# Denominators from in-place merges: accumulating transfers between neighbouring steps, and twelve places for the weights

## The chip, the cores and the metric

The program runs on one core of a Trainium2 chip. The metric is the device time of one execution in microseconds, lower is better. Every time below is of the kernel before the change.

## The reference

The input x has 4 sequences of 2048 tokens with 512 features. It is normalised per token; what counts here is the attention over it, 16 heads of 32 features:

```python
xn = _layernorm(x, axis=-1)
q, k, v = jnp.split(xn @ w_qkv, 3, axis=-1)       # then (B, 16, S, 32)
q, k = _spectral_filter(q, mask), _spectral_filter(k, mask)
scores = jnp.einsum('bhqd,bhkd->bhqk', q, k) / math.sqrt(dh)
attn = jax.nn.softmax(scores, axis=-1)
out = jnp.einsum('bhqk,bhkd->bhqd', attn, v)       # then @ w_out + b_out
```

A mixture-of-experts branch on the same normalised rows (a gate over 8 experts, capacity 100, one shared expert matrix) and x itself are added to the result.

## The kernel before, in words

Four parts follow each other: `project` makes q, k and v of all tokens and writes them to HBM, `route` does the expert branch, `attend` the attention, `finish_rows` the last projection. Only `attend` is changed.

`attend` goes through 64 units. A unit is one chunk of 512 queries for a quad of four heads; four units in a row (c = 0 to 3) share a quad's keys and values, and there are 16 quads. In a unit the 2048 keys are taken in 16 steps of 128. For each step and head TensorE makes a 128x512 block of scores in one of three PSUM banks `ex` (S in the order below), ScalarE takes its exponential into `probs` (line 1173), and TensorE multiplies the four blocks of a step by v into `o_ps` (V, `sums`, one step behind, line 1228). The scores have the row maximum subtracted already: two extra rows of `q_exp` carry it, in a high and a low half. The maxima of a unit are found one unit ahead: 32 groups of two matmuls each into one of two banks `mx` (G, `max_group`, line 846), each reduced by VectorE (line 1074). After the last group of a unit VectorE takes the row maxima, TensorE transposes them (T, `turn_rows`, line 1204, once per unit), VectorE splits them, and SP copies them into the two rows of `q_exp` (line 970).

The denominators are sums of the weights over all keys. The weights of a step are a tile of 128 x 2048 floats, and the tiles of a unit are added on three roads: GpSimd adds nine steps into `acc` (line 1124, eight adds); GpSimd issues transfers that copy step 0 to `dma_acc` (line 1115) and accumulate steps 3, 5, 8, 10 and 13 onto it (line 1117), each after the last has landed (`dma_added`); step 15 stays where it is. In the next unit `close` (C, line 1240) sums the three tiles over the keys by matmuls with a matrix of ones, three terms of four matmuls (each of two instructions). ScalarE reads the result (`read_d`, line 1150), SP spreads it over partitions (line 980), VectorE takes the reciprocal (`invert`, line 1051, ahead of group `INVERT_AT` of the maxima), SP stores it to HBM (line 982), waits for that to land and loads it four times, once per head (line 986), and GpSimd multiplies it onto the output (`divide`, line 1101).

`probs` has eight places of one step; step s uses place s mod 8. ScalarE waits, before the first exponential of a step, till the multiplication by v and the addition of the place's former step are done.

TensorE's work in a unit stands in a string, `ORDER`, that is read letter by letter: S, G, V, C, T as above. The first 24 G of a unit (less those already done; `EARLY` = 8) belong to the next unit, the last 8 to the one after it. The other engines run in the order of their own loops. SP's list (`unit`, line 988) is in order too: the loads of q_max, then in unit c = 2 head 0 of the next quad's k_max; after the output was read, the second half of K and V where c = 0; q_exp of the next unit; the denominators with their three groups of transfers; then, where c = 2, heads 1 and 2 of k_max, and where c = 3, `load_kv` for the first half of the next quad's K and V; then the rows of maxima of the next unit; then the store of the divided output.

Of the kernel before, what the change touches and what calls it, by code (L numbers as in the profile page):

```python
# [850 lines left out]
def attend(nc, g):  # L851
# [10 lines left out]
    RP = 8  # L862
# [5 lines left out]
    ON_DMA = [0, 3, 5, 8, 10, 13]  # L868
    ON_POOL = [s for s in range(LAST) if s not in ON_DMA]
    ADDS = len(ON_POOL) - 1  # L870
    INVERT_AT = 26
    DIVIDE_AT = 5
    READ_SUMS_AT = 6
    CLOSE_AT = 18
    READ_DENOMINATORS_AT = CLOSE_AT + 1
# [3 lines left out]
    ORDER = ("SSSGSGSSVSGSSGSVSSGSGSSVSGSSCGSGSVSSGGSSVGSSGSVGSGSSSGVSGSSSGSVSSSGSGVGSSSGSVGSSGSVV"  # L879
             "SSGSTSVSSGGSSSVGSGSVSSGGSSSVSG")  # L880
    assert [ORDER.count(k) for k in "SGVCT"] == [EXPS, GR, STEPS, 1, 1]

    def position(n):

        return n + (n >= CLOSE_AT)

    FREE_GR, FREE_PV, FREE_EX = 2 * GR, STEPS, EXB

    with ExitStack() as ctx:
# [12 lines left out]
        probs = sb("probs", [P, RP, HQ, CH], F32)  # L902
# [7 lines left out]
        dma_acc = sb("dma_acc", [P, 2, HQ, CH], F32)  # L910
# [25 lines left out]
        dma_added = sem("dma_added")  # L936
        dma_begun = sem("dma_begun")
# [10 lines left out]
        with nc.Block() as block:  # L948
# [142 lines left out]
            def _(pool):  # L1091
# [10 lines left out]

                def unit(v, v2, u, before):

                    pool.wait_ge(d_done, v + 1)
                    for s in range(LAST):
                        slot = (u * STEPS + s) % RP
                        if s in ON_DMA:
                            j = ON_DMA.index(s)
                            pool.wait_ge(p_ready, v * EXPS + (FREE_EX + HQ * (s + 1)))  # L1110
                            if j or before:
                                pool.wait_ge(dma_added, v * (16 * len(ON_DMA)) + 16 * j)
                            pool.sem_inc(dma_begun, 1)
                            if j == 0:
                                pool.dma_start(dma_acc[:, u, :, :], probs[:, slot, :, :]).then_inc(dma_added, 16)  # L1115
                            else:
                                pool.dma_start(dma_acc[:, u, :, :], probs[:, slot, :, :], accum_op=ALU.add).then_inc(dma_added, 16)  # L1117
                        elif s != ON_POOL[0]:
                            n = ON_POOL.index(s) - 1
                            pool.wait_ge(p_ready, v * EXPS + (FREE_EX + HQ * (s + 1)))  # L1120
                            a = probs[:, (u * STEPS + ON_POOL[0]) % RP, :, :] if n == 0 else acc[:, u, :, :]
                            if n:
                                pool.wait_ge(on_pool, v * ADDS + (ADDS + n))
                            nc.gpsimd.tensor_tensor(acc[:, u, :, :], a, probs[:, slot, :, :], ALU.add).then_inc(on_pool, 1)  # L1124
                            if n == DIVIDE_AT and before:
                                divide(v - 1, v2 - (1 - u), 1 - u)
# [3 lines left out]
                with pool.Fori(1, UNITS // 2) as i:  # L1130
                    unit(i * 2, i, 0, True)
                    unit(i * 2 + 1, i, 1, True)
                divide(UNITS - 1, UNITS // 2 - 1, 1)

            @block.scalar
            def _(act):
# [15 lines left out]
                def unit(v, u, before):  # L1152
                    for s in range(STEPS):
                        for h in range(HQ):
# [5 lines left out]
                            if h == 0:  # L1160

                                old = s - RP
                                act.wait_ge(pv_done, v * STEPS + (FREE_PV + old + 1))
                                back, at = (1, old + STEPS) if old < 0 else (0, old)
                                if at == LAST:
                                    act.wait_ge(d_done, v + (3 - back))
                                elif at in ON_DMA:
                                    if before or not back:
                                        act.wait_ge(dma_added, v * (16 * len(ON_DMA)) + 16 * (ON_DMA.index(at) + 1 - back * len(ON_DMA)))
# [287 lines left out]
```

## Time and profile before

| | us |
|---|---|
| median of 3 runs | 4353.59 |
| lowest and highest run | 4345.57, 4353.78 |
| the profiled execution | 4347.22 |
| its span | 4345.5 |
| TensorE busy | 3988.2 |
| VectorE busy | 2844.7 |
| GpSimd busy | 2826.7 |
| ScalarE busy | 2468.6 |

The span reaches from the first to the last instruction of the profiled execution, which takes 1.7 us more in all. Matmuls are pipelined, so a busy TensorE need not be at its peak, and the time between two starts says more than the length of one. The mean granted clock of TensorE is 0.962 of full speed. Attention takes most of the span, from about 780 to 4140 us.

### The profile page before, as it was taken

The page shows a single profiled execution, that of the slowest core. Times are in us where ns is not written, and L with a number is a line of the kernel's source. Part 1 is how long each engine was busy: PE and PEld are TensorE (multiplying, and loading weights), DVE is VectorE, ACT ScalarE, POOL GpSimd, SP SyncE. Part 2 cuts the span into 40 slices and gives each one's busy share as a digit, 9 for nine tenths or more (in the row PEclk, how much of TensorE's full clock was granted, in tenths as well). Part 3 has the DMA queues.
Part 4 walks back from the last instruction along what each step waited for, and adds up shares of the span by engine and source line. Part 5 has one row for each costly group of instructions (what it writes and reads, how often), then busy time and mean ns, then how long its engine had stood idle before and what let it go on. Part 6 is the DMA issues. An engine that isn't in the chain of part 4 may idle for free. (4 is left out here: it accounts for less than half of the span.)

```text
span 4345.5 us, 75590 instructions
## 1 busy us (share of the span) xinstructions
PE 3988.2 (92%) x21828; PEld 1309.2 (30%) x21828; DVE 2844.7 (65%) x2936; ACT 2468.6 (57%) x4558; POOL 2826.7 (65%) x1017
## 2 busy tenths in 40 slices
PE   6999995899999999999999999999999999999869
PEld 3444442222222222222222222222222222222224
DVE  4333327777777777777777777777777777777334
ACT  2222220466666666666666666666666666666711
POOL 0000001578888888787878787888778888888833
PEclk8999997899999999999999999999999999999979
DMA  3444433567777777777676777777777677777667
GB/s 112 143 142 133 142 113 88 132 160 168 165 167 171 161 171 163 167 170 173 157 176 154 177 158 173 158 172 163 171 162 174 159 171 159 171 163 169 140 209 271
DMA packets 326207, 700.71 MB, mean 161 GB/s; under 512 B 56417, under 2 KB 220769, under 8 KB 276609
## 3 DMA queue, kind: packets, MB, share of 16 engines
q0 software_dynamic: 61184, 422.74, 44.7%
q1 hardware_dynamic: 256192, 259.45, 20.2%
q10 hardware_dynamic: 8640, 16.78, 1.0%
q14 instruction: 168, 1.37, 0.1%
q8 instruction: 23, 0.38, 0.0%
HBM read 209.07 MB, written 102.83 MB: 72 GB/s over the span
## 5 line engine op out<-in xcount | busy, mean ns | idle before, releaser
L1074 DVE TENSOR_REDUCE part<-mx 128x1 f32<-128x1024 f32 x2016 | 2378.6, 1220 | 852.6 <-PE mx L846 844.9
L1173 ACT ACTIVATE probs<-ex 128x512 f32<-128x512 f32 x4096 | 2183.0, 600 | 1063.8 <-PE ex L1220 956.3
L1124 POOL TENSOR_TENSOR acc<-acc,probs 128x2048 f32<-128x2048 f32 x448 | 2146.5, 4791 | 48.9 <-ACT probs L1173 43.3
L1220 PE MATMUL ex<-q_exp,k_exp 98*128 98x512 f16 x4096 | 1316.9, 386 | 84.2 <-ACT probs L1173 80.9
L846 PE MATMUL mx<-k_max,q_max 96*128 96x512 f16 x4096 | 1213.4, 385 | 19.9 <-DMA q_max<-qk_scratch 13.1
L1228 PE MATMUL o_ps<-probs,v_sb 128*32 128x512 f32 x8192 | 1095.1, 613 | 0.7 <-ACT probs L1173 0.7
L1220 PEld LDWEIGHTS ex<-q_exp,k_exp 98*128 98x128 f16 x4096 | 366.4, 97 | 1130.7 <-ACT probs L1173 731.2
L846 PEld LDWEIGHTS mx<-k_max,q_max 96*128 96x128 f16 x4096 | 363.1, 98 | 714.8 <-DVE part L1074 296.7
L1117 POOL DMA_DIRECT2D dma_acc<-probs x320 | 297.9, 931 | 370.8 <-ACT probs L1173 184.2
L467 PE MATMUL mm<-xt,qk_w 128*128 128x512 f16 x1536 | 335.5, 380 | 0.0
L202 POOL DMA_DIRECT2D xs<-in_L_attn_x x14 | 10.5, 750 | 483.3 <-PEq L457 482.9
L1124 POOL TENSOR_TENSOR acc<-probs 128x2048 f32<-128x2048 f32 x64 | 291.6, 4556 | 8.4 <-ACT probs L1173 7.4
L1228 PEld LDWEIGHTS o_ps<-probs,v_sb 128*32 128x32 f32 x8192 | 168.4, 108 | 405.0 <-ACT probs L1173 212.2
L271 ACT ACTIVATE qk_out<-mm,w_inv 128x512 f16<-128x512 f32 x128 | 88.0, 687 | 243.4 <-PE mm L467 243.4
L345 DVE SCALAR_TENSOR_TENSOR qk_out<-mm,w_inv,qk_out 128x512 f16<-128x512 f32 x128 | 95.6, 747 | 196.8 <-ACT qk_out L271 196.8
L467 PEld LDWEIGHTS mm<-xt,qk_w 128*128 128x128 f16 x1536 | 149.2, 98 | 185.6 <-ACT v_out L280 5.9
L467 PE MATMUL mm<-v_w,xt 128*128 128x512 f16 x768 | 172.9, 386 | 24.4 <-DVE xt L318 24.4
L1386 PE MATMUL prod<-out_w,a_halves 128*128 128x512 f16 x768 | 168.3, 383 | 26.3 <-DVE a_halves L1397 26.3
L1115 POOL DMA_DIRECT2D dma_acc<-probs x64 | 38.1, 595 | 215.9 <-DMA dma_acc<-probs 132.3
L1240 PE MATMUL ex<-acc,ones 128*32 128x512 f32 x512 | 79.5, 695 | 89.3 <-DMA dma_acc<-probs 68.2
L1373 POOL TENSOR_TENSOR base_in<-base_in,b_out_sb 128x2048 f32<-128x2048 f32 x16 | 73.3, 4579 | 102.9 <-DMA base_in<-base_scratch 102.9
L280 ACT ACTIVATE v_out<-mm 128x512 f32<-128x512 f32 x64 | 38.2, 597 | 158.9 <-PE mm L467 146.5
(154 smaller groups left out, 1295.0 us busy)
## 6 DMA issues: line engine op xcount, KB each, us to landing
dma_acc<-probs POOLq DMA_DIRECT2D x384, 1024.0 KB, 7.2
qk_scratch<-qk_out SPq DMA_DIRECT2D x128, 256.0 KB, 2.1
q_max<-qk_scratch SPq DMA_DIRECT2D x192, 128.0 KB, 2.6
k_max<-qk_scratch SPq DMA_DIRECT2D x192, 128.0 KB, 2.7
k_exp<-qk_scratch SPq DMA_DIRECT2D x192, 128.0 KB, 4.7
q_exp<-qk_scratch SPq DMA_DIRECT2D x192, 128.0 KB, 5.9
xs<-in_L_attn_x POOLq DMA_DIRECT2D x16, 1024.0 KB, 6.4
v_scratch<-v_out SPq DMA_DIRECT2D x64, 256.0 KB, 2.4
```

Of the source, the lines that this page charges most:

```text
L271: nc.scalar.activation(qk_out[:, m % QK_RING, 0, :], mm[m % MM_RING][:, :], ACT.Copy, scale=w_inv[:, 2 + m // QUADS:3 + m // QUADS]).then_ ...
L345: nc.vector.scalar_tensor_tensor(out=qk_out[:, m % QK_RING, 1, :], in0=mm[m % MM_RING][:, :], scalar=w_inv[:, 2 + m // QUADS:3 + m // QUAD ...
L467: last = nc.tensor.matmul(mm[n % MM_RING][:, :], lhs(a, j), rhs(b, j), start=(j == k == 0), stop=(j == KB - 1 and k == len(PRODUCTS) - 1))
L846: last = nc.tensor.matmul(bank[:, k * CH:(k + 1) * CH], g["q_max"][:, u, h, j * P:(j + 1) * P], g["k_max"][:, h, 2 * half + k, :], start=T ...
L1074: nc.vector.reduce_max(part[:, u, n:n + 1], mx[(u * (GR + 1) + n) % 2][:, :], AX.X).then_inc(mx_read, 1)
L1117: pool.dma_start(dma_acc[:, u, :, :], probs[:, slot, :, :], accum_op=ALU.add).then_inc(dma_added, 16)
L1124: nc.gpsimd.tensor_tensor(acc[:, u, :, :], a, probs[:, slot, :, :], ALU.add).then_inc(on_pool, 1)
L1173: nc.scalar.activation(probs[:, (u * STEPS + s) % RP, h, :], ex[position(n) % EXB][:, :], ACT.Exp, scale=SCALE).then_inc(p_ready, 1)
L1220: nc.tensor.matmul(ex[position(n) % EXB][:, :], k_exp[:, s // TT, h, s % TT * P:(s % TT + 1) * P], q_exp[:, u, h, :], start=True, stop=Tru ...
L1228: last = nc.tensor.matmul(o_ps[h * DH:(h + 1) * DH, :], v_sb[:, s // TT, s % TT, h * DH:(h + 1) * DH], probs[:, (u * STEPS + s) % RP, h, : ...
L1240: last = nc.tensor.matmul(d_ps[h * DH:(h + 1) * DH, :], ones[:, :], weights[:, h, :], start=(k == 0), stop=(k == len(terms) - 1))
L1386: last = nc.tensor.matmul(prod[t][:, :], a_halves[:, u, a, q, t * P:(t + 1) * P], out_w[:, b, q, :], start=(q == a == b == 0), stop=(q == ...
```

## The change

Six accumulating transfers per unit are kept, but each adds a step onto its neighbour in `probs`, in place: 1 onto 0, 4 onto 3, 6 onto 5, 9 onto 8, 12 onto 11, 14 onto 13 (`merge`). `dma_acc` and its copy go, each merge has a semaphore of its own, and none waits for another. GpSimd then adds the six merged tiles and steps 2, 7 and 10, in the order of `ADDED`, again eight adds; the last two of a unit, and the last merge, are done in the next unit. Step 15 stays alone, so the close has two terms. `probs` gets twelve places: four that are shared by two steps of a unit each, eight with one step per unit. `ORDER` is another string, the close stands after 29 S instead of 18, the reciprocal before group 30 of the maxima instead of 26. SP's list is as before.

```diff
@@ -859,25 +859,35 @@
-    RP = 8
...
     LAST = STEPS - 1
-    ON_DMA = [0, 3, 5, 8, 10, 13]
-    ON_POOL = [s for s in range(LAST) if s not in ON_DMA]
-    ADDS = len(ON_POOL) - 1
-    INVERT_AT = 26
-    DIVIDE_AT = 5
+    MERGED = [0, 3, 5, 8, 11, 13]
+    ADDED = [(0, 2), (3,), (7,), (5,), (10,), (8,), (11,), (13,)]
+    ADDS = len(ADDED)
+    SHARED = 4
+    ALONE = MERGED + [15, 7]
+    SLOT = {s: SHARED + j for j, s in enumerate(ALONE)}
+    SLOT.update((s, k % SHARED) for k, s in enumerate(s for s in range(STEPS) if s not in ALONE))
+    SLOTS = SHARED + len(ALONE)
+
+    def slot_before(s):
+
+        older = [(t - STEPS, t) for t in range(STEPS)] + [(t, t) for t in range(s)]
+        at, t = max((at, t) for at, t in older if SLOT[t] == SLOT[s])
+        return t, int(at < 0)
+
+    INVERT_AT = 30
-    CLOSE_AT = 18
-    READ_DENOMINATORS_AT = CLOSE_AT + 1
+    CLOSE_AT = 29
+    READ_DENOMINATORS_AT = CLOSE_AT + 0
...
-    ORDER = ("SSSGSGSSVSGSSGSVSSGSGSSVSGSSCGSGSVSSGGSSVGSSGSVGSGSSSGVSGSSSGSVSSSGSGVGSSSGSVGSSGSVV"
-             "SSGSTSVSSGGSSSVGSGSVSSGGSSSVSG")
+    ORDER = ("GSSGSSGSVSSGSGSVSGSGSSSVSGSSVSSGSGSVGSSGSSVSGSSSGCVSGGSSVSGSSGVSSGSGSSSGSVSSGSGSVSGS"
+             "VSGTSSVSSGSGSSVGSSGSSGSSVGSGSV")
...
-        probs = sb("probs", [P, RP, HQ, CH], F32)
+        probs = sb("probs", [P, SLOTS, HQ, CH], F32)
...
-        dma_acc = sb("dma_acc", [P, 2, HQ, CH], F32)
...
+                def merge(v, j):
+
+                    d = MERGED[j]
+                    pool.wait_ge(p_ready, v * EXPS + (FREE_EX + HQ * (d + 2)))
+                    pool.wait_ge(pv_done, v * STEPS + (FREE_PV + d + 1))
+                    pool.sem_inc(merge_begun, 1)
+                    pool.dma_start(probs[:, SLOT[d], :, :], probs[:, SLOT[d + 1], :, :], accum_op=ALU.add).then_inc(merged[j], 16)
+
+                def term(v, s):
+
+                    if s in MERGED:
+                        pool.wait_ge(merged[MERGED.index(s)], v * 16 + 16)
+                    else:
+                        pool.wait_ge(p_ready, v * EXPS + (FREE_EX + HQ * (s + 1)))
+                    return probs[:, SLOT[s], :, :]
+
+                def add(v, u, n):
+
+                    if n == 0:
+                        pool.wait_ge(d_done, v + 1)
+                        a = term(v, ADDED[0][1])
+                    else:
+                        pool.wait_ge(on_pool, v * ADDS + (ADDS + n))
+                        a = acc[:, u, :, :]
+                    nc.gpsimd.tensor_tensor(acc[:, u, :, :], a, term(v, ADDED[n][0]), ALU.add).then_inc(on_pool, 1)
+
                 def unit(v, v2, u, before):
 
-                    pool.wait_ge(d_done, v + 1)
-                    for s in range(LAST):
-                        slot = (u * STEPS + s) % RP
-                        if s in ON_DMA:
-                            j = ON_DMA.index(s)
-                            pool.wait_ge(p_ready, v * EXPS + (FREE_EX + HQ * (s + 1)))
-                            if j or before:
-                                pool.wait_ge(dma_added, v * (16 * len(ON_DMA)) + 16 * j)
-                            pool.sem_inc(dma_begun, 1)
-                            if j == 0:
-                                pool.dma_start(dma_acc[:, u, :, :], probs[:, slot, :, :]).then_inc(dma_added, 16)
-                            else:
-                                pool.dma_start(dma_acc[:, u, :, :], probs[:, slot, :, :], accum_op=ALU.add).then_inc(dma_added, 16)
-                        elif s != ON_POOL[0]:
-                            n = ON_POOL.index(s) - 1
-                            pool.wait_ge(p_ready, v * EXPS + (FREE_EX + HQ * (s + 1)))
-                            a = probs[:, (u * STEPS + ON_POOL[0]) % RP, :, :] if n == 0 else acc[:, u, :, :]
-                            if n:
-                                pool.wait_ge(on_pool, v * ADDS + (ADDS + n))
-                            nc.gpsimd.tensor_tensor(acc[:, u, :, :], a, probs[:, slot, :, :], ALU.add).then_inc(on_pool, 1)
-                            if n == DIVIDE_AT and before:
-                                divide(v - 1, v2 - (1 - u), 1 - u)
+                    if before:
+                        merge(v - 1, 5)
+                        add(v - 1, 1 - u, 6)
+                    merge(v, 0)
+                    if before:
+                        add(v - 1, 1 - u, 7)
+                    merge(v, 1)
+                    add(v, u, 0)
+                    merge(v, 2)
+                    add(v, u, 1)
+                    add(v, u, 2)
+                    merge(v, 3)
+                    add(v, u, 3)
+                    add(v, u, 4)
+                    merge(v, 4)
+                    if before:
+                        divide(v - 1, v2 - (1 - u), 1 - u)
+                    add(v, u, 5)
 
                 unit(0, 0, 0, False)
                 unit(1, 0, 1, True)
                 with pool.Fori(1, UNITS // 2) as i:
                     unit(i * 2, i, 0, True)
                     unit(i * 2 + 1, i, 1, True)
+                merge(UNITS - 1, 5)
+                add(UNITS - 1, 1, 6)
+                add(UNITS - 1, 1, 7)
                 divide(UNITS - 1, UNITS // 2 - 1, 1)
...
                             if h == 0:
 
-                                old = s - RP
-                                act.wait_ge(pv_done, v * STEPS + (FREE_PV + old + 1))
-                                back, at = (1, old + STEPS) if old < 0 else (0, old)
+                                at, back = slot_before(s)
+                                act.wait_ge(pv_done, v * STEPS + (FREE_PV + at + 1 - back * STEPS))
                                 if at == LAST:
                                     act.wait_ge(d_done, v + (3 - back))
-                                elif at in ON_DMA:
+                                elif at - 1 in MERGED:
                                     if before or not back:
-                                        act.wait_ge(dma_added, v * (16 * len(ON_DMA)) + 16 * (ON_DMA.index(at) + 1 - back * len(ON_DMA)))
+                                        act.wait_ge(merged[MERGED.index(at - 1)], v * 16 + 16 * (1 - back))
                                 else:
-                                    act.wait_ge(on_pool, v * ADDS + (ADDS * (1 - back) + max(ON_POOL.index(at), 1)))
+                                    n_add = [at in terms for terms in ADDED].index(True)
+                                    act.wait_ge(on_pool, v * ADDS + (ADDS * (1 - back) + n_add + 1))
                             act.wait_ge(ex_done, v * EXPS + (n + 1))
-                            nc.scalar.activation(probs[:, (u * STEPS + s) % RP, h, :], ex[position(n) % EXB][:, :], ACT.Exp, scale=SCALE).then_inc(p_ready, 1)
+                            nc.scalar.activation(probs[:, SLOT[s], h, :], ex[position(n) % EXB][:, :], ACT.Exp, scale=SCALE).then_inc(p_ready, 1)
...
-                                                probs[:, (u * STEPS + s) % RP, h, :], start=(s == 0), stop=(s == STEPS - 1))
+                                                probs[:, SLOT[s], h, :], start=(s == 0), stop=(s == STEPS - 1))
                     last.then_inc(pv_done, 1)
 
                 def close(v, u):
 
                     pe.wait_ge(on_pool, v * ADDS + 2 * ADDS)
-                    pe.wait_ge(dma_added, v * (16 * len(ON_DMA)) + 16 * len(ON_DMA))
                     pe.wait_ge(p_ready, v * EXPS + (FREE_EX + EXPS))
-                    terms = (acc[:, u, :, :], dma_acc[:, u, :, :], probs[:, (u * STEPS + LAST) % RP, :, :])
+                    terms = (acc[:, u, :, :], probs[:, SLOT[LAST], :, :])
```

## Rows read from the trace of the kernel before

**Rows 1.** The page: busy time, share of the span and instructions of each engine.
```profile
PE 3988.2 (92%) x21828; PEld 1309.2 (30%) x21828; DVE 2844.7 (65%) x2936; ACT 2468.6 (57%) x4558; POOL 2826.7 (65%) x1017
```
**Rows 2.** Waits from 1000 to 4000: waiting line, releaser: us, times, longest.
```profile
PE ex L1220 <- ACT probs L1173: 74.8, 29, 4.3
...
PE ex L1240 <- DMA dma_acc<-probs: 59.7, 30, 4.6
```
**Rows 3.** Timeline of TensorE, start us, us: five of the 64 transposes, one close.
```profile
782.13 0.42 PE L1204 MATMUL mx<-ident,row_max 128*16 128x128 f32 x1
...
832.58 0.27 PE L1204 MATMUL mx<-ident,row_max 128*16 128x128 f32 x1
...
881.26 0.27 PE L1204 MATMUL mx<-ident,row_max 128*16 128x128 f32 x1
...
931.66 0.27 PE L1204 MATMUL mx<-ident,row_max 128*16 128x128 f32 x1
...
959.54 1.93 PE L1240 MATMUL ex<-acc,ones 128*32 128x512 f32 x8 [6.69 <-DMA dma_acc<-probs]
...
989.30 0.27 PE L1204 MATMUL mx<-ident,row_max 128*16 128x128 f32 x1
...
4069.48 0.27 PE L1204 MATMUL mx<-ident,row_max 128*16 128x128 f32 x1
```
**Rows 4.** Timeline of TensorE, 2000 to 2056: close, S, G, V, T, a wait.
```profile
2004.53 1.07 PE L1240 MATMUL ex<-acc,ones 128*32 128x512 f32 x8 [1.46 <-DMA dma_acc<-probs]
...
2007.24 0.61 PE L846 MATMUL mx<-k_max,q_max 96*128 96x512 f16 x2
2007.69 0.38 PE L1220 MATMUL ex<-q_exp,k_exp 98*128 98x512 f16 x1
...
2008.65 1.07 PE L1228 MATMUL o_ps<-probs,v_sb 128*32 128x512 f32 x8
2009.65 0.60 PE L1220 MATMUL ex<-q_exp,k_exp 98*128 98x512 f16 x2
2010.09 1.03 PE L846 MATMUL mx<-k_max,q_max 96*128 96x512 f16 x4
...
2031.85 0.27 PE L1204 MATMUL mx<-ident,row_max 128*16 128x128 f32 x1
...
2047.41 0.61 PE L1220 MATMUL ex<-q_exp,k_exp 98*128 98x512 f16 x1 [3.50 <-ACT probs L1173]
```
**Rows 5.** Timeline of GpSimd, 2000 to 2060: accumulating issues, two adds, a division.
```profile
2018.56 0.88 POOL L1117 DMA_DIRECT2D dma_acc<-probs  x1 [2.78 <-ACT probs L1173]
2019.17 9.43 POOL L1124 TENSOR_TENSOR acc<-acc,probs 128x2048 f32<-128x2048 f32 x2
...
2038.26 0.88 POOL L1117 DMA_DIRECT2D dma_acc<-probs  x1 [4.29 <-DMA dma_acc<-probs]
...
2043.37 1.54 POOL L1101 TENSOR_TENSOR a_sb<-o_sb,inv_sb 128x512 f32<-128x512 f32 x1
```
**Rows 6.** Landing after issue, lines 1115 (copy, first row) and 1117 (accumulating, second).
```profile
DMA to landing us min/median/max: 4.4/4.6/8.5
...
DMA to landing us min/median/max: 7.0/7.3/9.4
```
**Rows 7.** Timeline of SP's transfers, 2000 to 2060, a unit with c = 3.
```profile
2022.10 0.38 SPq L982 DMA_DIRECT2D inverse_scratch<-inv_dense  x1
2025.74 1.85 SPq L986 DMA_DIRECT2D inv_sb<-inverse_scratch  x4
2027.77 1.29 SPq L827 DMA_DIRECT2D k_exp<-qk_scratch  x3
...
2034.21 0.97 SPq L970 DMA_DIRECT2D q_exp<-max_hi  x1
```
**Rows 8.** Landing: the row issued at 2034.21, then all stores of line 982.
```profile
q_exp<-max_hi SPq DMA_DIRECT2D x1, 4.0 KB, 5.9
...
DMA to landing us min/median/max: 1.4/2.0/5.5
```

More of the change, by code:

```diff
@@ L935, in attend @@
         pv_done = sem("pv_done")
-        dma_added = sem("dma_added")
-        dma_begun = sem("dma_begun")
+        merged = [sem(f"merged{j}") for j in range(len(MERGED))]
+        merge_begun = sem("merge_begun")
         dense_in = sem("dense_in")
```

## The prediction

> **What bounds the kernel now.** I began with the page's busy line: TensorE is busy for 92% of the span, the next engine for 65% [rows 1]. So the question is what TensorE still waits for. Its own waits in the attention stage are two: 74.8 us in 29 waits of a score matmul for a ScalarE exponential, and 59.7 us in 30 waits of the closing matmuls for the last accumulating transfer [rows 2]. That stretch (1000 to 4000) holds 57 units, so a unit waits (74.8 + 59.7) / 57 = 2.36 us. I then timed the units by the one transpose that each issues: 64 of them, the first at 782.13 and the last at 4069.48, so (4069.48 - 782.13) / 63 = 52.18 us per unit [rows 3]. One unit has no wait at all: 832.58 to 881.26, 48.68 us [rows 3]. The difference, 3.5 us, is 2.36 us of waits and 1.1 us that follows them: the unit with a wait of 6.69 us takes 57.64 us, 2.3 us more than unit plus wait [rows 3], and after the 3.50 us wait at 2047.41 a score matmul is written with 0.61 us where it had 0.38 [rows 4]; the granted clock has dropped to its lower level after the idle time.
>
> Both waits have one root, the chain on dma_acc. Each accumulating transfer takes 7.0 to 9.4 us to land, 7.3 in the middle [rows 6], and waits for the one before. The close waits for the sixth. The score matmul at 2047.41 [rows 4] is the fourth of a new unit. It wants the bank of the first one, whose exponential wants the place of step 8 of the old unit, and the transfer of that step left only at 2038.26, after 4.29 us of GpSimd's waiting for the one before it [rows 5].
>
> **The change, part by part.** *Close.* It has two terms instead of three. Three take 2007.24 - 2004.53 = 2.71 us [rows 4], so one is 0.90 us on TensorE's path: -0.9 us per unit.
>
> *No chain of transfers.* A merge waits for its two steps and for TensorE's use of the place it overwrites, never for another merge. I place it with TensorE's own costs at full clock [rows 4]: S 0.22 us (two in 2010.09 - 2009.65), G 0.45 (2007.69 - 2007.24), V 1.00 (2009.65 - 2008.65), T 0.1, C 2.71. The old ORDER sums to 64 x 0.22 + 32 x 0.45 + 16 x 1.0 + 2.7 + 0.1 = 47.3, measured 48.7, so I stretch by 1.03. The new one sums to 46.4, stretched 47.8 us. In the new unit, counted from its first letter, V number 2, 5, 7, 10, 13 and 15 end at 6.4, 14.5, 22.1, 31.4, 38.5 and 45.4 us; these are the earliest times of merges 0 to 5. GpSimd needs 9.43 / 2 = 4.7 us for an add [rows 5], 4.6 between starts, 0.6 from a merge's issue to its next start (2018.56 to 2019.17), and 1.5 for the division. Its list then runs: merge 1 at 14.5, an add, merge 2 at 22.1 (2.4 us idle before it), two adds, merge 3 at 31.9, two adds, merge 4 at 41.7, division, an add, merge 5 at 48 to 49, an add that needs merge 4 (49.0), merge 0, the add that needs merge 5 (landed 8 us into the next unit), done near 13. The close is at 19.2, with 6 us to spare. ScalarE's waits have more: step 4 of a unit (12.6 us in) takes the place released by the old merge 4, landed 1 to 3 us in; step 6 that of merge 5, landed by 8, wanted at about 19. So the waits of [rows 2] go, 2.36 us, and the 1.1 us of low clock with them. GpSimd's own work, 8 x 4.6 + 6 x 0.6 + 1.5 = 41.9 us, stays under 47.8.
>
> *Copy turned into accumulation.* The first transfer was a copy and lands in 4.6 us in the middle; now all six accumulate, at 7.3 [rows 6]. Nobody waits for merge 0 before 15 us. Cost 0 by that cover; without it 2.7 us.
>
> Together 0.9 + 2.36 + 1.1 = 4.4 us per unit (52.18 - 47.8), times 63: **-278 us**. End of the stage: one closing term less at the low clock, -2 us; GpSimd is as late there as now. The stages before and after are untouched: 0.
>
> *The inversion moves later, and SP's list behind it.* The reciprocal moves from group 26 to 30, and the close before it from S 18 to S 29. Old ORDER: group 25 is issued 25.8 us into the unit, its maximum ends 1.9 later, T is at 38.0; so the inverse goes out 10 us ahead of T, as it does (store 2022.10, T 2031.85 [rows 4, 7]). New ORDER: group 29 at 31.8, reciprocal 33.7, **store at 34.1**, T at 36.9, the next unit's first S at 48.2. SP works in order: store, wait till it has landed, four loads of inv_sb (2025.74 to 2027.77, 2.0 us [rows 7]), then in every fourth unit load_kv of the next quad (2027.77 to 2034.21, 6.4 us [rows 7]), in the unit before that two heads of k_max, and only then the rows of maxima that the next unit's first S needs.
>
> What does the store take? Between 1.4 and 5.5 us in this trace, 2.0 in the middle [rows 8]. The one of 2022.10 had landed by 2025.7, when the load behind it goes out; the accumulating transfer of 2018.56 landed at about 2025.6, 7.0 us after its issue [rows 5 to 7]. The stores of 19 more units, set beside GpSimd's list in the same way, follow suit: one that is issued a microsecond or more behind an accumulating transfer lands with it, the others within 2 us. So the bounds are 1.4 us and a whole accumulation, 7. By the list above merge 3 (31.9) is in flight until 39.2: I take **5.1 us**. Then inv_sb is issued 39.3 to 41.3.
>
> In an ordinary unit the rows go out at 41.3 to 42.5 and land by 45 (merge 4 is issued at 41.7, too late to hold most of them): 3 us of cover, cost 0; held by merge 4 they would cost 0.9.
> In a unit that loads K and V, the burst starts at 41.3. In the old kernel a burst from 2027.77, with the accumulation in flight that follows the two adds begun at 2019.17 [rows 5], had its first row of maxima out at 2034.21, landed 5.9 us later [rows 7, 8], 12.4 us from its start. There it fitted: the next unit's first S comes 10.7 us after T by the sum, at 2042.5. Now 41.3 + 12.4 = 53.7 to 54.6 against 48.2: TensorE waits **6.4 us** (bounds: 2.4 if the store lands in 1.4; 9.5 if merge 5 holds the second row). With 2.3 to 2.4 us of low clock behind it, as after the 6.69 us wait [rows 3], 8.8 us. There are 15 such units: **+132 us**.
> In the unit before it k_max of head 1 goes out at 41.3 to 43.5, under merge 4, and lands with it at 49 to 50, while the new ORDER begins with the G that reads it, at 47.8. Wait 2 us, low clock 1 us, 15 units: **+45 us** (0 to 12 us each; the upper end if held by merge 5).
>
> The Trainium skill, page "DMA: Bandwidth & Descriptors", section "Queues, rings and completion order", says the semaphore increment of a transfer is a strongly ordered write that lands only after every earlier write of that DMA engine, whichever queue it came from. By that rule the trace agrees (2025.7 against 2025.6), and it speaks against this change, which keeps an accumulation in flight for most of a unit. The same page, section "Anatomy of one DMA — SWDGE (gpsimd) path", fits 2.0 us plus bytes over 436 GB/s, an estimate of 4.4 us for 1 MB; that suits the copies (4.6), but the accumulations measured 7.3, and the measurement decides. With 4.4 the store would be through at 36.3 and the wait in the K and V units near 3.5 us, some 70 us less in all.
>
> Sum: -278 - 2 + 132 + 45 = -103 us on the profiled execution's 4347.2 us (span 4345.5 and 1.7 around it): 4244. The median shown, 4353.6, is 6 us above that execution, the lowest 2 below; I put **4245 us**.
>
> **The rivals.**
> *A, SP's loads are not late.* If merge 3 goes out only after the store, or the store lands in 1.4 us, the burst starts at 37.7 and ends at 50.6: 2.4 us of wait and 1 us of clock in 15 units, 51 us, and no loss with k_max: 4347 - 280 + 51 = 4118; with no loss at all 4067. For it: the stores of the old kernel differ from unit to unit. Against: merge 3's time hangs on three adds behind a fixed point.
> *B, slower than before.* Merge 5 is issued at 48 to 49, before merge 4 (8 to 9 us with the burst beside it) is through, and holds the rows and k_max up to its own landing, 57 to 58. Then the K and V unit waits 9.4 and the k_max unit 9.2, with 2.3 each of clock: 23 us per quad, 15 quads, 348 us, less 280: 4415. It decides from 18.7 us per quad on. For it: transfers issued up to 49 are close to that issue. Against: in the old kernel a merge issued after a row (at 2038.26, the row at 2034.21) did not hold it back: it landed at 2040.1 [rows 5, 7, 8].
> *C, the new order's own crowding.* Its runs such as GSSGSSG and SSSG may ask for maxima and exponentials faster than two and three banks allow. The old order loses 1.4 us per unit to such things (48.7 against 47.3); at 3.5 the unit is 49.9 and the time 4244 + 132 = 4376 with main's stalls, 4199 without. I give C alone, with half of it, 4310.
> *D, it doesn't do what it says*: the waits of [rows 2] only change their names, as the close needs merge 5 now where it needed the sixth transfer before. Then only the closing term is gained, 57 us and 2: 4288. Against it: the 6 us of cover ahead of the close.
>
> **How the numbers follow.** Main 0.52 (4150 to 4300), A 0.27 (4060 to 4150), B 0.08, C 0.10, D 0.03. The range from 4060 to 4320 leaves out B and some of C. Main's own range is 4170 to 4300. A difference of 0.2% is about what a measurement can tell here. Faster takes main, A, and most of C and D: 0.87; slower B and some of C: 0.10; same 0.03.
>
> **What would show it.** The transposes should stand 47.8 us apart in two units of four; at 49 to 51 where k_max is loaded; and at 56 to 57 where K and V are. No wait of the closing matmuls, none of ScalarE for a transfer. The reciprocal 3.2 us ahead of T, the store's landing on that of merge 3, and the first S of each quad waiting for q_exp or k_exp from SP. If all units are alike at 47.8, the step on SP is wrong; if an ordinary unit is above 49, the crowding or the hold of its rows is what I missed.

## The result, and the profile after

The changed kernel is slower: 4434.12 us median of four runs (4431.23 to 4440.34) against 4352.37, a ratio of 1.0193 (95% interval 1.0175 to 1.0211). The profiled execution takes 4436.78 us, its span is 4435.1, 89.6 us more than before. The forecast was 4245 us (range 4060 to 4320), and faster.

The page's busy times and issues, to be set beside [rows 1]:

```profile
PE 3966.2 (89%) x21315; PEld 1302.9 (29%) x21316; DVE 2845.4 (64%) x2936; ACT 2496.2 (56%) x4558; POOL 2840.5 (64%) x1017
...
probs<-probs POOLq DMA_DIRECT2D x384, 1024.0 KB, 7.5
```

TensorE has less to do and is idle for longer. The waits from 1000 to 4000 us (waiting line, releaser: us, times, longest) answer to [rows 2]:

```profile
PE ex L1254 <- DMA q_exp<-max_lo: 169.6, 27, 9.7
...
ACT probs L1207 <- issue: 84.4, 14, 6.2
PE ex L1254 <- ACT probs L1207: 65.7, 14, 4.9
```

Neither the old chain nor the close (line 1273 now) is among TensorE's waits any more. In their place a score matmul waits for the row of maxima that SP copies into `q_exp`, 27 times, and 14 times for ScalarE: 4.7 us each, where it was 29 times and 2.6 us each. ScalarE in turn waits 14 times for nothing that the profile shows ("issue").

The transposes, one per unit, answer to [rows 3]. The first, two in a row from the middle, and the last:

```profile
779.35 0.42 PE L1238 MATMUL mx<-ident,row_max 128*16 128x128 f32 x1
...
2763.40 0.27 PE L1238 MATMUL mx<-ident,row_max 128*16 128x128 f32 x1
...
2811.24 0.27 PE L1238 MATMUL mx<-ident,row_max 128*16 128x128 f32 x1
...
4160.99 0.28 PE L1238 MATMUL mx<-ident,row_max 128*16 128x128 f32 x1
```

The mean is (4160.99 - 779.35) / 63 = 53.68 us a unit, 1.50 more than before, and 1.50 x 63 = 94 us is what the units lose; the first transpose comes 2.8 us earlier and the part behind the last is 1.9 us shorter, which leaves the 89.6 of the span. But the unit without a wait takes 47.84 us (2763.40 to 2811.24), 0.84 less than before. The four intervals that begin there are 47.84, 54.18, 55.00 and 60.67 us. Granted clock in each of the four (stretch, length, busy times of TensorE, weight loads, VectorE, ScalarE and GpSimd, clock, DMA share, GB/s):

```profile
2763.40:2811.24 47.84, 47.79 (x274) 14.18 (x273) 38.46 (x36) 35.30 (x67) 44.02 (x16) 1.00 0.81 167
2811.24:2865.42 54.18, 49.41 (x275) 14.40 (x274) 38.55 (x36) 35.41 (x67) 42.75 (x16) 0.97 0.70 149
2865.42:2920.42 55.00, 50.24 (x274) 14.71 (x273) 38.64 (x36) 35.50 (x67) 42.68 (x16) 0.94 0.73 160
2920.42:2981.09 60.67, 50.91 (x274) 14.78 (x273) 38.64 (x36) 35.51 (x67) 41.90 (x16) 0.89 0.75 166
```

I name an interval by the border between two units that it holds. c0/c1 has no wait; c1/c2 the wait for ScalarE; c2/c3 the first S of the unit behind the loads of k_max; c3/c0 the first S behind the loads of K and V. Means over the 56 intervals from the 6th to the 62nd transpose, 14 of each kind, interval and, in brackets, TensorE's waits in it, us:

| kernel | c0/c1 | c1/c2 | c2/c3 | c3/c0 |
|---|---|---|---|---|
| before | 52.21 (2.33) | 51.93 (2.11) | 50.91 (1.76) | 53.74 (3.09) |
| after | 47.84 (0) | 54.41 (4.69) | 55.00 (4.54) | 59.04 (8.40) |

The unit at the border c3/c0, first GpSimd's merges, then SP's transfers, then TensorE (start us, us); they answer to [rows 5, 7]:

```profile
2916.36 0.87 POOL L1118 DMA_DIRECT2D probs<-probs  x1
...
2926.43 0.86 POOL L1118 DMA_DIRECT2D probs<-probs  x1
...
2932.84 1.05 POOL L1118 DMA_DIRECT2D probs<-probs  x1
...
2917.58 0.38 SPq L991 DMA_DIRECT2D inverse_scratch<-inv_dense  x1
2923.57 1.84 SPq L995 DMA_DIRECT2D inv_sb<-inverse_scratch  x4
2925.60 1.28 SPq L827 DMA_DIRECT2D k_exp<-qk_scratch  x3
...
2932.25 1.37 SPq L973 DMA_DIRECT2D v_sb<-v_scratch  x1
2933.67 0.55 SPq L979 DMA_DIRECT2D q_exp<-max_hi  x1
2934.27 0.71 SPq L979 DMA_DIRECT2D q_exp<-max_lo  x1
...
2941.75 1.03 PE L1254 MATMUL ex<-q_exp,k_exp 98*128 98x512 f16 x2 [9.74 <-DMA q_exp<-max_lo]
```

(The first, second and third row are merges 3, 4 and 5.) Merge 3 goes out at 2916.36. The store follows 1.2 us behind it, at 2917.58, and SP's next step comes only at 2923.57, 6.0 us later and 7.2 behind the merge. The K and V burst then starts at 2925.60, 5.2 us behind T, where it had started 4.1 ahead of T (2027.77 and 2031.85, [rows 4, 7]); the rows of maxima leave at 2933.67 and 2934.27, and TensorE has stood still since 2932.0 when they land.

### The profile page after: what moved, and what is told of

Read it like the earlier page. It is cut to its first block and busy times, and to the rows that moved or that the text cites. A ratio compares the mean times of both kernels' runs of the same rounds, so it can differ in the third digit from the quotient of the medians.

```text
span 4435.1 us, 74503 instructions
## 1 busy us (share of the span) xinstructions
PE 3966.2 (89%) x21315; PEld 1302.9 (29%) x21316; DVE 2845.4 (64%) x2936; ACT 2496.2 (56%) x4558; POOL 2840.5 (64%) x1017
## 5 line engine op out<-in xcount | busy, mean ns | idle before, releaser
L1136 POOL TENSOR_TENSOR acc<-acc,probs 128x2048 f32<-128x2048 f32 x448 | 2085.4, 4655 | 142.0 <-DMA probs<-probs 122.0
L1254 PE MATMUL ex<-q_exp,k_exp 98*128 98x512 f16 x4096 | 1379.1, 394 | 258.1 <-DMA q_exp<-max_lo 181.4
L846 PE MATMUL mx<-k_max,q_max 96*128 96x512 f16 x4096 | 1257.8, 392 | 22.2 <-DMA q_max<-qk_scratch 13.2
L1262 PE MATMUL o_ps<-probs,v_sb 128*32 128x512 f32 x8192 | 1123.8, 621 | 0.2 <-ACT o_sb L1178 0.2
L1254 PEld LDWEIGHTS ex<-q_exp,k_exp 98*128 98x128 f16 x4096 | 375.3, 98 | 1409.9 <-ACT probs L1207 830.4
L1118 POOL DMA_DIRECT2D probs<-probs x384 | 347.0, 904 | 560.2 <-PE o_ps L1262 329.4
L846 PEld LDWEIGHTS mx<-k_max,q_max 96*128 96x128 f16 x4096 | 374.3, 100 | 637.1 <-DVE part L1083 249.9
L1383 ACT ACTIVATE a_halves<-a_in 128x2048 f16<-128x2048 f32 x16 | 30.6, 1910 | 146.6 <-DMA a_in<-attn_scratch 135.5
```

Source lines behind the costliest of these rows:

```text
L846: last = nc.tensor.matmul(bank[:, k * CH:(k + 1) * CH], g["q_max"][:, u, h, j * P:(j + 1) * P], g["k_max"][:, h, 2 * half + k, :], start=T ...
L1118: pool.dma_start(probs[:, SLOT[d], :, :], probs[:, SLOT[d + 1], :, :], accum_op=ALU.add).then_inc(merged[j], 16)
L1136: nc.gpsimd.tensor_tensor(acc[:, u, :, :], a, term(v, ADDED[n][0]), ALU.add).then_inc(on_pool, 1)
L1254: nc.tensor.matmul(ex[position(n) % EXB][:, :], k_exp[:, s // TT, h, s % TT * P:(s % TT + 1) * P], q_exp[:, u, h, :], start=True, stop=Tru ...
L1262: last = nc.tensor.matmul(o_ps[h * DH:(h + 1) * DH, :], v_sb[:, s // TT, s % TT, h * DH:(h + 1) * DH], probs[:, SLOT[s], h, :], start=(s = ...
```

## The experiments

Each kernel is the changed one with the edit shown, unless it says otherwise. The table at the end has all intervals.

**SP's loads of the next quad ahead of the inverse.** `denominators` is cut in two: `spread` (the d_dense transfers) stays, `inverse` (wait for the reciprocal, store, wait, inv_sb) goes behind the loads of k_max and of K and V.

```diff
                     if before:
-                        denominators(v - 1, (c + 1) % 2)
+                        spread(v - 1, (c + 1) % 2)
...
                         load_kv(qb + 1, 0)
+                    if before:
+                        inverse(v - 1, (c + 1) % 2)
                     if in_quad or more:
                         rows(v + 1, (c + 1) % 2)
```

> The changed kernel with one difference in SP's list: the d_dense transfers stay where they are, and the loads of the next quad's k_max (c = 2) and of its K and V (c = 3) go out before SP waits for the reciprocal, not after the four inv_sb loads. Theory 1 (SP's list is late because the inverse's store is held by merge 3, and K, V and k_max stand behind it): the K and V burst starts near 30 us into the unit instead of 41, lands by 44, and of the waits at quad ends (4.5 and 8.3 us, with 2 to 2.4 us of low clock) only those of the rows of maxima can stay, at most about 1 us each; 15 quads x (7.2 + 10.6) = 267 us less, so 4434 to about 4170-4200. Theory 2 (the rows themselves are held by merges 4 and 5, whatever stands ahead of them): the waits shrink by less than half, 4330 to 4400.

Measured: 4274.1 us (ratio to the kernel before 0.9832, 0.9816 to 0.9849), 160 us less than the change. The interval c2/c3 is 47.85 us with no wait, c3/c0 54.18 with 3.96. SP's transfers in a unit with c = 2:

```profile
2757.62 2.47 SPq L827 DMA_DIRECT2D k_max<-qk_scratch  x3
2762.84 0.37 SPq L999 DMA_DIRECT2D inverse_scratch<-inv_dense  x1
2768.82 1.84 SPq L1003 DMA_DIRECT2D inv_sb<-inverse_scratch  x4
2770.71 0.55 SPq L979 DMA_DIRECT2D q_exp<-max_hi  x1
```

The store is held for 6.0 us as before, and it doesn't matter, since of what TensorE waits for only the rows stand behind it. Theory 1 holds for the loads, but the time lies between the ranges of the two theories. It promised 4170 to 4200, because at c3/c0 I had not seen that ScalarE's wait lies underneath: with K and V on time TensorE waits there for ScalarE instead. The next run takes that up.

**ScalarE's loop turned every four units.**

```diff
-                unit(0, 0, False)
-                unit(1, 1, True)
-                with act.Fori(1, UNITS // 2) as i:
-                    unit(i * 2, 0, True)
-                    unit(i * 2 + 1, 1, True)
+                for k in range(4):
+                    unit(k, k % 2, k > 0)
+                with act.Fori(1, UNITS // 4) as i:
+                    for k in range(4):
+                        unit(i * 4 + k, k % 2, True)
```

> The changed kernel, ScalarE's loop turned every four units instead of every two; nothing else. Theory 1 (the 4.7 us for which TensorE waits at the start of unit c = 2, and 6 us of ScalarE's with no releaser in the profile, is the turn of ScalarE's loop: its next instructions come by a transfer that is held by the merges in flight): that wait goes in all quads, 4.7 us and 1.7 of low clock, 16 x 6.4 = 100 us less, 4434 to about 4335; at c = 0 it stays hidden under the wait for K and V. Theory 2 (ScalarE waits for a place of probs, that is for a merge or an add): nothing changes, 4434.

Measured: 4306.14 us (0.9902, 0.9886 to 0.9919), 128 us less. c1/c2 has no wait and takes 47.84 us. So that wait is the turn of the loop, not a place in `probs`. More than the expected 100 us: c3/c0 shrank too, by 1.3 us, and c2/c3 by 0.7. Why they did stays open. The turn of the loop is not the reason, since it still stands at c3/c0 (a turn every four units, at c = 0) and never stood at c2/c3.

**The same edit in the kernel before.**

> The kernel before, with ScalarE's loop turned every four units instead of every two. Theory 1 (its wait of 2.0 to 4.3 us in every second unit is the turn of ScalarE's loop, and not the chain on dma_acc, as the prediction had it): the wait goes in every second of its places, 16 times 2.5 us and about 1.5 of low clock, 60 us less, 4352 to about 4290, if the close doesn't wait longer in exchange. Theory 2 (the place of step 8 and its accumulating transfer): nothing changes, 4352.

Measured: 4343.57 us against 4346.49, ratio 0.9992 (0.9983 to 1.0002): no change that can be told. But the waits moved. From 1000 to 4000 us:

```profile
PE ex L1240 <- DMA dma_acc<-probs: 98.0, 43, 4.0
PE ex L1220 <- ACT probs L1173: 41.2, 14, 5.0
```

Against [rows 2], the 29 waits for ScalarE are 14, so they were the turn of its loop; and the close waits 43 times instead of 30, 38.3 us longer. c1/c2 fell from 51.93 to 49.40 us and c2/c3 rose from 50.91 to 53.15. Both theories of mine fail: the wait had the cause of theory 1, and the chain of six transfers took back all that it gave. In the old kernel that chain set the pace, and the turn was hidden by it.

**Both edits.**

> The changed kernel with both edits, SP's loads of the next quad ahead of the inverse and ScalarE's loop of four units. If both theories hold, three of four units take 47.8 us and the one with the turn of the loop 52 to 54: a quad of 196 to 198 us against 215.4 now, 4434 - 16 x 18 = about 4140. If only one holds, 4200 to 4340.

Measured: 4170.69 us (0.9594, 0.9578 to 0.9610): faster than both kernels. Three intervals take 47.84 to 47.88 us, c3/c0, with the turn, 54.35. It missed the 4140 by 30 us, though the quad comes to 197.9 us and 196 to 198 were expected: the gain of some 18 us a quad had been counted for 16 quads. The 14 quads of the table give 14 x 18.4 = 257 us, the seven units outside them, which had few of the waits, only 12.

**ScalarE's loop of sixteen units, with SP's loads early.** The edit as above, with 16 for 4.

> The changed kernel with SP's loads of the next quad ahead of the inverse, and ScalarE's loop turned every sixteen units. If the turn of that loop is what is left (54.4 us for the unit with it, 47.85 for the others), twelve more turns go, 12 x 6.5 = 78 us: 4170 to about 4092. If ScalarE's instructions, fetched in line, come late as often as after a turn, or the wait moves to another engine's loop, it stays between 4130 and 4170.

Measured: 4108.4 us (0.9450, 0.9434 to 0.9466). The turns are worth what was said, and a new small wait eats some of it: in 10 intervals of the stage the close waits for GpSimd's last add, up to 1.7 us, as here (T at 1987.95), where that add waits 3.30 us for merge 5, issued at 2005.31:

```profile
2005.31 1.16 POOL L1128 DMA_DIRECT2D probs<-probs  x1
...
2015.18 4.52 POOL L1146 TENSOR_TENSOR acc<-acc,probs 128x2048 f32<-128x2048 f32 x1 [3.30 <-DMA probs<-probs]
...
2019.76 1.07 PE L1283 MATMUL ex<-acc,ones 128*32 128x512 f32 x8 [1.49 <-POOL acc L1146]
```

The 3.30 us are not what makes this interval special: the add waits 2.4 to 3.8 us in the other units of three quads too, and no close waits there. But merge 5 goes out 17.4 us after T here and 14.6 to 15.2 after T in the others. GpSimd comes late out of the unit before, where a merge issued just behind the burst of K and V landed after 11.3 us instead of 7.0; whether that is all of the delay is open.

**No merges.** What is left out: the six transfers, so that the denominators lack six steps.

```diff
-                    pool.dma_start(probs[:, SLOT[d], :, :], probs[:, SLOT[d + 1], :, :], accum_op=ALU.add).then_inc(merged[j], 16)
+                    pool.sem_inc(merged[j], 16)
```

> The changed kernel without the six accumulating transfers: GpSimd raises their semaphores in their place, so the denominators lack steps 1, 4, 6, 9, 12 and 14. Theory 1 (it is the accumulations in flight that hold SP's transfers and ScalarE's next instructions): the store lands in 1.5 to 2 us instead of 6.0; the K and V burst starts near 37.5 us and lands faster, waits of at most 1 us at quad ends, ScalarE's turn 2.7 us instead of 6, so about 2 us of TensorE's waiting at every second unit: 48.5 to 49 us per unit, about 4110 to 4160. Theory 2 (the lists and the loop are late by themselves, merges or not): the waits keep half of their length or more, 4280 and above.

Measured: 4087.52 us (0.9400, 0.9381 to 0.9418), theory 1, somewhat faster still. The stores land in

```profile
DMA to landing us min/median/max: 1.5/1.5/1.5
```

instead of, in the changed kernel,

```profile
DMA to landing us min/median/max: 1.5/6.0/6.7
```

There is no wait at c2/c3, and SP's list is unchanged. The turn is still there but short: TensorE waits 0.90 us at it at c1/c2 instead of 4.69, and 0.80 at c3/c0. ScalarE waits

```profile
2626.83 2.56 ACT L1207 ACTIVATE probs<-ex 128x512 f32<-128x512 f32 x5 [2.27 <-PE ex L1254]
```

2.27 us (named after a matmul, but it stands at the same place of the list). So both, the late list and the long turn, need the merges in flight.

**Plain copies instead of accumulations.** Each overwrites its neighbour instead of adding to it.

```diff
-                    pool.dma_start(probs[:, SLOT[d], :, :], probs[:, SLOT[d + 1], :, :], accum_op=ALU.add).then_inc(merged[j], 16)
+                    pool.dma_start(probs[:, SLOT[d], :, :], probs[:, SLOT[d + 1], :, :]).then_inc(merged[j], 16)
```

> The changed kernel with the six transfers as plain copies onto the same places, without the accumulation (the denominators are wrong by that). A copy landed in 4.6 us where an accumulation took 7.3. Theory 1 (what holds is a transfer of 1 MB in flight, for as long as it is): the store of 34.1 is held until 31.9 + 4.6 = 36.5, by 2.4 us instead of 5.1 to 6.0; the quad-end waits fall to about 1 and 4 us, the turn of ScalarE's loop costs 3 instead of 4.7: about 4230 to 4290. Theory 2 (only accumulations hold others): as without merges, 4110 to 4160.

Measured: 4163.72 us (0.9575, 0.9556 to 0.9594): in neither range, 66 us under that of theory 1 and 4 us above that of theory 2, so that the time alone doesn't decide. The landings do. Landings of the copies, then of the store:

```profile
DMA to landing us min/median/max: 4.3/4.7/7.3
...
DMA to landing us min/median/max: 3.1/3.2/3.5
```

In one unit the copy goes out at 2747.99, the store at 2749.49, and SP's next step comes at 2752.78:

```profile
2747.99 0.57 POOL L1118 DMA_DIRECT2D probs<-probs  x1
...
2749.49 0.38 SPq L991 DMA_DIRECT2D inverse_scratch<-inv_dense  x1
2752.78 1.85 SPq L995 DMA_DIRECT2D inv_sb<-inverse_scratch  x4
```

That is 4.8 us after the copy: the store is held until the copy has landed (3.2 us, where I expected 2.4). So a plain 1 MB copy holds the store just as an accumulation does, for as long as it is in flight. Theory 2 falls; theory 1 had the sizes of the waits too large (0 at c2/c3, 2.35 at c3/c0 and 1.52 at the turn were measured, where I had 1, 4 and 3).

**The reciprocal two groups earlier.**

```diff
-    INVERT_AT = 30
+    INVERT_AT = 28
```

> The changed kernel with INVERT_AT 28 instead of 30: the reciprocal two groups earlier, about 2.4 us. The d_dense transfers of the close land near 29 us into the unit (held by merge 2), the reciprocal would be at about 30.5 to 31. Theory 1 (the store is late because merge 3, issued at 31.9, is ahead of it): at 31.2 it is ahead of merge 3 and lands in 1.5 to 2 us, the K and V burst starts at 35.5 instead of 41, the waits of 4.5 and 8.3 us fall to 0 and 2 or 3: about 130 to 200 us less, 4434 to 4230-4300. Theory 2 (the hold doesn't depend on which was issued first): the gain is the 2.4 us per quad end alone, 15 x 4.8 = 72 us, about 4360.

Measured: 4277.07 us (0.9836, 0.9819 to 0.9852): one number, and 157 us less than the change. All stores land in 1.5 us. A unit with c = 3 (T at 2821.20), GpSimd, then SP:

```profile
2817.14 0.88 POOL L1118 DMA_DIRECT2D probs<-probs  x1
...
2815.38 0.38 SPq L991 DMA_DIRECT2D inverse_scratch<-inv_dense  x1
2816.87 1.84 SPq L995 DMA_DIRECT2D inv_sb<-inverse_scratch  x4
2818.90 3.74 SPq L827 DMA_DIRECT2D k_exp<-qk_scratch  x3
```

The store leaves 1.8 us ahead of merge 3 instead of 1.2 behind it. It is 3 us earlier and done 7.5 us earlier against T, and no wait of TensorE at the quad ends is left but the turn of ScalarE's loop. Theory 1.

**The reciprocal earlier, and fewer turns or none.** First sixteen units per turn, then the 64 units in line (`for k in range(UNITS): unit(k, k % 2, k > 0)`).

> The changed kernel with INVERT_AT 28 and ScalarE's loop turned every sixteen units; SP's list as it was. invert28 took 4277 with no wait at quad ends and one of 3.6 to 4.8 us at every second unit; 28 of 31 turns go at about 6.5 us each: 4277 - 182 = 4095. It should lie a little under sp_early_act16 (4108), which still waits 1.4 us for an add in every fourth unit. If the two waits had hidden something behind them (GpSimd's chain, the close), 4110 to 4150.

> As invert28_act16, but ScalarE's 64 units stand in line, with no loop. Three more turns go, 3 x 6.5 = 20 us: about 4075, 47.85 us for every unit. If instructions fetched in line come late now and then as they do after a turn, 4090 or more.

Measured: 4112.67 us (0.9452, 0.9437 to 0.9468) and 4104.08 us (0.9434, 0.9419 to 0.9450), both slower than expected, the second by 29 us. In line ScalarE's turn has gone altogether; from 1000 to 4000 us TensorE is left with

```profile
PE ex L1270 <- POOL acc L1136: 34.9, 12, 19.0
...
PE mx L846 <- DVE part L1083: 7.1, 11, 1.7
PE ex L1251 <- DMA v_sb<-v_scratch: 4.0, 2, 2.0
PE ex L1251 <- ACT probs L1207: 3.3, 12, 0.3
```

(19.0 of the first line is the end of the stage.) The close waits for GpSimd's last add in c0/c1, one unit behind the burst of K and V (1.52 us there with the waits for VectorE), and twice a score matmul waits for v_sb. Instructions in line do not come late: ScalarE's waits without a releaser are 0.6 us in all. The intervals of the three variants at 4104 to 4113 us overlap; each beats both kernels by over 5%.

All intervals, us, as above:

| kernel | c0/c1 | c1/c2 | c2/c3 | c3/c0 | time |
|---|---|---|---|---|---|
| before | 52.21 (2.33) | 51.93 (2.11) | 50.91 (1.76) | 53.74 (3.09) | 4352 |
| before, loop of 4 | 52.52 (2.64) | 49.40 (0.76) | 53.15 (3.31) | 53.55 (2.96) | 4344 |
| after | 47.84 (0) | 54.41 (4.69) | 55.00 (4.54) | 59.04 (8.40) | 4434 |
| loads early | 48.02 (0.18) | 54.71 (4.71) | 47.85 (0) | 54.18 (3.96) | 4274 |
| loop of 4 | 47.93 (0.08) | 47.84 (0) | 54.30 (4.22) | 57.75 (7.23) | 4306 |
| both | 47.88 (0.03) | 47.85 (0) | 47.84 (0) | 54.35 (4.06) | 4171 |
| loads early, loop of 16 | 48.64 (0.80) | 47.90 (0.05) | 47.85 (0) | 48.92 (0.79) | 4108 |
| no merges | 47.85 (0) | 48.73 (0.90) | 47.85 (0) | 48.63 (0.80) | 4088 |
| plain copies | 47.85 (0) | 49.93 (1.52) | 47.85 (0) | 52.21 (2.35) | 4164 |
| reciprocal earlier | 47.85 (0) | 54.78 (4.68) | 47.84 (0) | 54.37 (4.10) | 4277 |
| and loop of 16 | 48.87 (0.80) | 47.85 (0) | 47.85 (0) | 49.47 (1.05) | 4113 |
| and in line | 49.50 (1.52) | 47.85 (0) | 47.84 (0) | 48.41 (0.43) | 4104 |

## Why the prediction was wrong

*The gain* was right where it was made: a unit without waits was put at 47.8 us and takes 47.84, the close costs one term less, GpSimd's list holds (its merges 3, 4 and 5 stand 10.1 and 6.4 us apart, 9.8 and 6.3 to 7.3 by the list), and no close waits for it. The crowding of rival C is ruled out by the same 47.84 us.

*The step that failed outright* is the sentence that the waits of [rows 2] go with the chain. The 59.7 us of the close did. The 74.8 us at the start of every second unit did not. I had read the wait at 2047.41 [rows 4] as one for the place of step 8, because the accumulation of 2038.26 [rows 5] landed at about the moment when ScalarE went on. The trace had rows against it. The first is the sum of such waits of ScalarE in the old kernel from 1000 to 4000 us: 29, as many as TensorE's. The others show one of them, two units after the wait at 2047.41:

```profile
ACT probs L1173 <- issue: 88.0, 29, 4.8
...
2149.45 0.60 ACT L1173 ACTIVATE probs<-ex 128x512 f32<-128x512 f32 x1 [0.17 <-PE ex L1220]
2152.75 1.57 ACT L1173 ACTIVATE probs<-ex 128x512 f32<-128x512 f32 x3 [2.70 <-issue]
```

"issue" means that nothing in the profile released it; the wait came every second unit, where a place of `probs` is wanted in each; and two units are one turn of ScalarE's loop. In the new kernel this turn costs TensorE 4.69 us and 1.9 of low clock at c1/c2, 54.41 - 47.84 = 6.6 us a quad that the sum had at nothing; about 16 x 6.6 = 105 us. It is longer than TensorE's old 2.1 us there; that merges in flight make it long is shown by the run without them (0.90 us).

*Two terms were too small.* The SP step itself came nearly as forecast: the store 2.8 us ahead of T (2917.58 against 2920.42), landing with merge 3, the burst 5.2 us behind T, where 4.4 had been worked out. But the store took 6.0 us, not 5.1, since merge 3 went out 4.1 us ahead of T (2916.36) and not 5.0, and so landed later. At c2/c3 TensorE waited 4.54 us and lost 2.6 to the low clock, 7.2 where 3 were counted: the rows of maxima, issued behind six k_max transfers, came 1.5 us after merge 4 (8.5 us to its landing). The sum had another wait there, that of the first G for k_max, which occurred once from 1000 to 4000 us (1.9 us); the rows behind k_max had no price in that unit. The difference is 15 x 4.2 = 62 us. At c3/c0 it was 8.40 us of wait, 11.2 in all, for 6.4 and 8.8: 15 x 2.4 = 36 us. In the unit of 60.67 us the second row lands at 2934.27 + 7.2 = 2941.5, 15.9 us behind the start of the burst, where 12.4 to 13.3 were counted. The landings there, of merge 5, the burst's last v_sb and the two rows:

```profile
probs<-probs POOLq DMA_DIRECT2D x1, 1024.0 KB, 11.3
v_sb<-v_scratch SPq DMA_DIRECT2D x1, 256.0 KB, 5.7
q_exp<-max_hi SPq DMA_DIRECT2D x1, 4.0 KB, 6.6
q_exp<-max_lo SPq DMA_DIRECT2D x1, 4.0 KB, 7.2
```

105 + 62 + 36 = 203 us; the miss is 4436.8 - 4244 = 193 on the profiled executions, so the three steps account for it within 10 us.

*The rival B* gave 4415 us, near the measured time, but by a mechanism that did not occur. It had the rows held to the landing of merge 5. That is at 2932.84 + 11.3 = 2944.1, and the second row landed at 2934.27 + 7.2 = 2941.5; at c2/c3 merge 5 lands some 6 us after the rows, which had gone out ahead of it.

The Trainium skill, page "DMA: Bandwidth & Descriptors", section "Queues, rings and completion order", has the rule that the semaphore's increment lands after every earlier write of its DMA engine, across queues. By that rule the store's landing agrees in each kernel here: 6.0 us behind an accumulation, 3.2 behind a copy, 1.5 with nothing just ahead. But not every small transfer behind a large one lands with it: the rows of 2933.67 and 2934.27 were issued 0.8 and 1.4 us behind merge 5, while merge 4 was still in flight, and landed 3.8 and 2.6 us before merge 5. Why these were let through and the store was not, no run here shows. What the prediction lacked was to ask who besides SP is late while transfers are in flight.

What stays open is what ScalarE waits for at the turn of its loop. Shown is that the wait goes with the turns and depends on what is in flight (0.9, 1.5 and 4.7 us for TensorE at c1/c2 with nothing, copies and accumulations). That it waits for its next instructions is argued, but the traces point there. The profile has a DMA queue named instruction. At the turn between T at 2811.24 and T at 2865.42 ScalarE's last exponential ends at 2821.94, one packet of that queue moves between 2825.8 and 2826.2, and ScalarE goes on at 2828.02 (the packet, then ScalarE):

```profile
q14 instruction: 1, 0.01, 6.0%
...
2828.02 2.06 ACT L1207 ACTIVATE probs<-ex 128x512 f32<-128x512 f32 x4 [6.08 <-issue]
```

In each of the 14 turns at c1/c2 such a packet moves 3.8 to 4.4 us after ScalarE has stopped, and ScalarE goes on 1.8 to 2.1 us after it; without merges it moves 0.4 to 0.6 us after the stop, and ScalarE goes on 1.7 to 1.9 us after it. In the loop of four c1/c2 has neither the packet nor the wait. The whole program moves 167 packets on that queue with a turn every two units, 119 with one every four and 55 with ScalarE's units in line. So what the merges lengthen is the time until the packet moves. What the packet holds no row says.

## What to carry to other kernels

A large transfer in flight can delay the completion of a small one issued behind it, on another queue too, as it did with the small store here; so before keeping such transfers in flight for most of the time, list each short chain that waits for a landing, above all an in-order list with bulk loads behind it, and put its small transfer just ahead of the large one or the bulk loads ahead of the wait. A wait that comes once per loop turn and has no releaser in the profile may be the loop's, and unrolling the engine's loop by a factor is a quick test for it. A wait that another hides is not paid until the other is taken away: here the loop of four was worth nothing in the old kernel and 128 us in the new one.

## What the runs showed of the hardware

- A store of 8 KB lands in 1.5 us with nothing issued just ahead of it, in 6.0 if a 1 MB accumulation was issued 1.2 us ahead, and in 3.2 if a 1 MB copy was issued 1.5 us ahead; 3 us of time for the reciprocal decided over 157 us.
- Two rows of 4 KB, issued 0.8 and 1.4 us behind a 1 MB accumulation while another was in flight, landed 3.8 and 2.6 us before it: the hold is not one by order of issue alone.
- The turn of ScalarE's loop costs ScalarE 2.1 to 2.4 us without merges and 6 with them (c1/c2), and within it a packet moves on the queue named instruction, 1.7 to 2.1 us before ScalarE goes on; at 47.8 us per unit and one turn in two units that was 6.6 us of the program's time per turn at c1/c2 of the changed kernel.
- Waits of 4.5 to 4.7 us cost TensorE 1.9 to 2.6 us more by the granted clock (0.97 and 0.94 in these intervals), one of 9.74 us 3.1 more (60.67 - 47.84 - 9.74, clock 0.89).
